# Linear attention's last product on two row halves of TensorE's array, with the loop of TensorE unrolled

## The diff under test

Heads 0 to 7 live in channels 0 to 63 and heads 8 to 15 in channels 64 to 127, and the block-diagonal state is zero between them. After the change each product is made as two: channels 0 to 63 (rows 0 to 63 of the array) with the 72 columns of the first 8 heads, and channels 64 to 127 with those of the last 8. The results of the two halves go to different PSUM banks, where two pixel tiles and two scales lie side by side (4 x 72 columns). VectorE reads the same number of elements in the new order, and its four multiplications a step now cover two tiles and one half each; TensorE waits for them twice a step, not four times. TensorE's loop over batch items is unrolled in the program. The set-up of the state is made half by half; its second part is cut here.

```diff
@@ -52,7 +52,9 @@
 QKV = KINDS * C
 KV = C + 2
 KVE = D + 1
-NUM = C + HEADS
+HALF = C // 2
+HALF_HEADS = HEADS // 2
+NUM = HALF + HALF_HEADS
 TAPS_ROW = 4 * P
 QUADRANT = 32
 
@@ -982,14 +984,15 @@
         q1 = sb("q1", [P, 2, STEP])
         ksum = sb("ksum", [P, 2, B])
         nums = sb("kv_and_ksum", [P, 2, B * NUM])
-        den, den_inv = sb("den", [P, STEP_TILES, 2, HEADS]), sb("den_inv", [P, STEP_TILES, 2, HEADS])
+        HALVES = [slice(g * HALF, (g + 1) * HALF) for g in range(2)]
+        den, den_inv = (sb(name, [P, 2, STEP_TILES // 2, 4, HALF_HEADS]) for name in ("den", "den_inv"))
         att = sb("att", [P, 2, STEP_TILES, 2, C])
         att_t = sb("att_t", [P, 2, 2, STEP])
         att_hi, att_lo = sb("att_t_hi", [P, 2, 2, STEP], F32R), sb("att_t_lo", [P, 2, 2, STEP], F32R)
         result = sb("result", [P, 4, STEP])
         kv1, kv2 = keep["kv1"], keep["kv2"]
         ps_q = bank("ps_q", [P, STEP])
-        ps_n = bank("ps_n", [P, STEP_TILES, 512])
+        ps_n = bank("ps_n", [P, 2, STEP_TILES // 2, 512])
         ps_t = [bank(f"ps_t{s}", [P, STEP_TILES, P]) for s in range(2)]
         ps_p = bank("ps_p", [P, STEP])
 
@@ -1072,13 +1075,15 @@
                     if not past(n, 3):
                         pe.wait_ge(nums_ready, 2)
                     for t in range(STEP_TILES):
-                        if past(n, 3):
-
-                            pe.wait_ge(att_done, STEP_TILES * (n - 3) + t + 1)
+                        if t % 2 == 0 and past(n, 3):
+
+                            pe.wait_ge(att_done, STEP_TILES * (n - 3) + t + 2)
                         for s in range(2):
-                            q = (q2[jn] if s else q1[:, jn % 2, :])[:, t * P:(t + 1) * P]
-                            mm = pe.matmul(ps_n[:, t, s * NUM:(s + 1) * NUM], q, nums[:, s, bass.ds(bn_ * NUM, NUM)],
-                                           start=True, stop=True)
+                            at = (2 * (t % 2) + s) * NUM
+                            for g in range(2):
+                                q = (q2[jn] if s else q1[:, jn % 2, :])[HALVES[g], t * P:(t + 1) * P]
+                                mm = pe.matmul(ps_n[:, g, t // 2, at:at + NUM], q, nums[HALVES[g], s, bn_ * NUM:(bn_ + 1) * NUM],
+                                               start=True, stop=True)
                     mm.then_inc(n_mm, 1)
                 if within(bt, B):
                     pe.wait_ge(att_done, STEP_TILES * (n - 2))
@@ -1091,12 +1096,12 @@
 
 
             for b in range(B):
-                mm = pe.matmul(ps_n[:, b // 3, b % 3 * KV:(b % 3 + 1) * KV], kv2[0:B * KVE, :],
+                mm = pe.matmul(ps_n[:, b // 6, b // 3 % 2, b % 3 * KV:(b % 3 + 1) * KV], kv2[0:B * KVE, :],
                                keep["pw_v"][0:B * KVE, b, :], start=True, stop=True)
             mm.then_inc(spread_mm, 1)
             for j in range(UNROLL):
                 slot(0, j)
-            with pe.Fori(1, B) as b:
+            for b in range(1, B):
                 for j in range(UNROLL):
                     slot(b, j)
             for j in range(LAST):
@@ -1189,10 +1194,10 @@
                                              op0=ALU.add, op1=ALU.add).then_inc(result_done, 1)
                 if within(bn_, B):
                     dve.wait_ge(n_mm, n - 1)
-                    src = ps_n[:, :, 0:2 * NUM].rearrange("p t (s e) -> p t s e", s=2)
+                    src = ps_n[:, :, :, 0:4 * NUM].rearrange("p g t (s e) -> p g t s e", s=4)
                     if past(n, 3):
                         dve.wait_ge(inv_done, n - 2)
-                    dve.tensor_scalar(den[:], src[:, :, :, C:NUM], ATT_EPS, None, ALU.add).then_inc(den_done, 1)
+                    dve.tensor_scalar(den[:].rearrange("p g t s h -> p (g t) s h"), src[:, :, :, :, HALF:NUM].rearrange("p g t s h -> p (g t) s h"), ATT_EPS, None, ALU.add).then_inc(den_done, 1)
                     dve.wait_ge(den_done, n - 1)
                     if past(n, 3):
                         dve.wait_ge(att_done, STEP_TILES * (n - 2))
@@ -1200,26 +1205,37 @@
                     dve.wait_ge(inv_done, n - 1)
                     if past(n, 4):
                         dve.wait_ge(t_mm, n - 3)
-                    for t in range(STEP_TILES):
-                        dve.tensor_tensor(att[:, jn % 2, t].rearrange("p s (h e) -> p s h e", e=D),
-                                          src[:, t, :, 0:C].rearrange("p s (h e) -> p s h e", e=D),
-                                          spread(den_inv[:, t], 3, D), ALU.mult).then_inc(att_done, 1)
+                    for t in range(STEP_TILES // 2):
+                        for g in range(2):
+                            dve.tensor_tensor(att[:, jn % 2, 2 * t:2 * t + 2, :, HALVES[g]].rearrange("p t s (h e) -> p (t s) h e", e=D),
+                                              src[:, g, t, :, 0:HALF].rearrange("p s (h e) -> p s h e", e=D),
+                                              spread(den_inv[:, g, t], 3, D), ALU.mult).then_inc(att_done, 1)
 
 
             sets = kv1[:].rearrange("p (b i e) -> p b i e", i=2, e=KV)
-            dve.tensor_tensor(by_batch[:, 0, :, 0:C], sets[:, :, 0, 0:C], sets[:, :, 1, 0:C], ALU.add)
+            for g, rows in enumerate(HALVES):
+                dve.tensor_tensor(by_batch[rows, 0, :, 0:HALF], sets[rows, :, 0, HALVES[g]], sets[rows, :, 1, HALVES[g]], ALU.add)
             dve.tensor_tensor(ksum[:, 0, :], sets[:, :, 0, C], sets[:, :, 1, C], ALU.add).then_inc(kv_step, 1)
             dve.wait_ge(kv_step, 1)
-            dve.tensor_tensor(by_batch[:, 0, :, C:NUM], spread(mask, 1, B), spread(ksum[:, 0, :], 2, HEADS), ALU.mult).then_inc(nums_ready, 1)
+            for g, rows in enumerate(HALVES):
+                mul = dve.tensor_tensor(by_batch[rows, 0, :, HALF:NUM], spread(mask[rows, g * HALF_HEADS:(g + 1) * HALF_HEADS], 1, B),
+                                        spread(ksum[rows, 0, :], 2, HALF_HEADS), ALU.mult)
+            mul.then_inc(nums_ready, 1)
...
```

More of the change, by code:

```diff
@@ L1214, in _ @@
+            mul.then_inc(nums_ready, 1)
             dve.wait_ge(spread_mm, 1)
             for i, (first, end) in enumerate(KV_PARTS):
-                src = ps_n[:, i, 0:(end - first) * KV].rearrange("p (b e) -> p b e", e=KV)
-                dve.tensor_tensor(by_batch[:, 1, first:end, 0:C].rearrange("p b (h e) -> p b h e", e=D),
-                                  src[:, :, 0:C].rearrange("p b (h e) -> p b h e", e=D), spread(spread(mask, 2, D), 1, end - first), ALU.mult)
+                src = ps_n[:, i // 2, i % 2, 0:(end - first) * KV].rearrange("p (b e) -> p b e", e=KV)
+                for g, rows in enumerate(HALVES):
+                    heads = mask[rows, g * HALF_HEADS:(g + 1) * HALF_HEADS]
+                    dve.tensor_tensor(by_batch[rows, 1, first:end, 0:HALF].rearrange("p b (h e) -> p b h e", e=D),
+                                      src[rows, :, HALVES[g]].rearrange("p b (h e) -> p b h e", e=D),
+                                      spread(spread(heads, 2, D), 1, end - first), ALU.mult)
@@ L1221, in _ @@
             dve.wait_ge(kv_step, 2)
-            dve.tensor_tensor(by_batch[:, 1, :, C:NUM], spread(mask, 1, B), spread(ksum[:, 1, :], 2, HEADS), ALU.mult).then_inc(nums_ready, 1)
+            for g, rows in enumerate(HALVES):
+                mul = dve.tensor_tensor(by_batch[rows, 1, :, HALF:NUM], spread(mask[rows, g * HALF_HEADS:(g + 1) * HALF_HEADS], 1, B),
+                                        spread(ksum[rows, 1, :], 2, HALF_HEADS), ALU.mult)
+            mul.then_inc(nums_ready, 1)
             for j in range(UNROLL):
```

## What the kernel has to compute

```
# first layer: attention along each row of the image, added to x
q, k, v = a @ wq.T + bq, a @ wk.T + bk, a @ wv.T + bv      # per pixel
x = a + softmax(q @ k.T / sqrt(128)) @ v * Wp              # within one row of 64 pixels

# second layer: multi-scale linear attention, 16 heads of 8 channels, twice
qkv = w_qkv @ x                                            # 384 channels
agg = grouped_1x1(depthwise_5x5(qkv), w_pw)                # 384 channels
for ms in (qkv, agg):                                      # 2 x 16 heads
    q, k, v = relu(q), relu(k), v with a column of ones
    kv  = k.T @ v                                          # 8 x 9, over all 4096 pixels
    o   = q @ kv                                           # pixels x 9
    att = o[:, :8] / (o[:, 8:] + 1e-15)
out = x + batchnorm(w_proj @ concat(att))                  # 256 -> 128 channels
```

## Baseline

| | |
|---|---|
| time, median of 3 (lowest, highest) | 1526.58 us (1523.6, 1528.08) |
| span of the profiled execution | 1525.5 us |
| TensorE matmul busy, whole span | 1443.7 us (95%) |
| VectorE, ScalarE, GpSimd busy | 1325.6, 973.1, 490.2 us |
| the third stage | from about 1195 us to the end |
| DMA | 170 GB/s over the span |

### One profiled run, no edit

One profiled execution on the slowest core, in us unless ns is written; L12 is line 12 of the kernel. 1 busy time (PEld: TensorE's weight loads), 2 busy tenths in 40 slices (PEclk: granted clock), 3 DMA queues, 4 the chain that ended last, 5 costly groups with the idle time before them and its releaser, 6 DMA issues. The chain is left out here.

```text
span 1525.5 us, 34807 instructions
## 1 busy us (share of the span) xinstructions
PE 1443.7 (95%) x11127; PEld 1340.2 (88%) x11127; DVE 1325.6 (87%) x2477; ACT 973.1 (64%) x1671; POOL 490.2 (32%) x375
## 2 busy tenths in 40 slices
PE   5999999999996999999999999999999899999998
PEld 4998988898885988899998889999888799999997
DVE  5999999999996999999999999999999566676675
ACT  3666666665664766667686666767766366666664
POOL 4343333333331111011011110101110377777775
PEclk9999999999998999999999999999999899999999
DMA  5556657557567877776666777666662455555552
GB/s 137 155 162 202 196 161 216 176 181 214 157 196 209 198 180 192 199 173 171 163 162 174 191 191 202 165 166 170 160 179 77 145 159 160 157 165 160 157 158 76
DMA packets 265756, 259.75 MB, mean 170 GB/s; under 512 B 13440, under 2 KB 226688, under 8 KB 259584
## 3 DMA queue, kind: packets, MB, share of 16 engines
q1 hardware_dynamic: 265728, 259.40, 61.9%
HBM read 158.69 MB, written 100.66 MB: 170 GB/s over the span
## 5 line engine op out<-in xcount | busy, mean ns | idle before, releaser
L714 PE MATMUL ps_dw<-raw_hi,hankel_hi 128*128 128x256 f32 x1152 | 348.2, 302 | 23.1 <-DVE raw_lo L879 9.6
L716 PE MATMUL ps_dw<-raw_hi,hankel_lo 128*128 128x256 f32 x1152 | 332.0, 288 | 0.0
L715 PE MATMUL ps_dw<-raw_lo,hankel_hi 128*128 128x256 f32 x1152 | 331.7, 288 | 0.0
L714 PEld LDWEIGHTS ps_dw<-raw_hi,hankel_hi 128*128 128x128 f32 x1152 | 220.8, 192 | 32.7 <-issue 32.7
L879 DVE TENSOR_TENSOR raw_lo<-raw_stage,raw_hi 128x256 fp32r<-128x256 f32 x384 | 233.5, 651 | 12.6 <-ACT raw_hi L817 7.9
L817 ACT CAST raw_hi<-raw_stage 128x512 fp32r<-128x512 f32 x192 | 228.4, 1190 | 9.9 <-DMA raw_stage<-raw_qkv 9.9
L715 PEld LDWEIGHTS ps_dw<-raw_lo,hankel_hi 128*128 128x128 f32 x1152 | 220.9, 192 | 0.0
L716 PEld LDWEIGHTS ps_dw<-raw_hi,hankel_lo 128*128 128x128 f32 x1152 | 220.3, 191 | 0.0
L875 DVE TENSOR_TENSOR hankel_lo<-hankel,hankel_hi 128x768 fp32r<-128x768 f32 x192 | 185.3, 965 | 8.5 <-ACT hankel_hi L812 8.5
L1161 POOL TENSOR_TENSOR att_t_lo<-att_t,att_t_hi 128x1024 fp32r<-128x1024 f32 x64 | 151.6, 2368 | 88.1 <-ACT att_t_hi L1134 88.1
L812 ACT CAST hankel_hi<-hankel 128x768 fp32r<-128x768 f32 x192 | 161.5, 842 | 4.2 <-DVE dw_v L949 3.6
(11 more groups left out here) (146 smaller groups left out, 3608.4 us busy)
## 6 DMA issues: line engine op xcount, KB each, us to landing
raw_stage<-raw_qkv SPq DMA_DIRECT2D x48, 1024.0 KB, 8.8
raw_qkv<-raw_stage SPq DMA_DIRECT2D x15, 3072.0 KB, 12.4
hankel<-in_taps SPq DMA_DIRECT2D x96, 292.0 KB, 5.9
hankel<-in_taps SPq DMA_DIRECT2D x96, 290.0 KB, 6.6
x_in<-in_x SPq DMA_DIRECT2D x64, 256.0 KB, 3.5
x_steps<-x SPq DMA_DIRECT2D x64, 256.0 KB, 2.3
q_aggregated<-raw_stage SPq DMA_DIRECT2D x256, 64.0 KB, 2.0
raw_stage<-q_aggregated SPq DMA_DIRECT2D x64, 256.0 KB, 3.4
```

Source lines behind the costliest of these rows:

```text
L714: pe.matmul(out, hankel_hi[k][:, c, at], raw_hi[k][:, c, :, tiles], start=m == 0, stop=False)
L715: pe.matmul(out, hankel_hi[k][:, c, at], raw_lo[k][:, c, :, tiles], start=False, stop=False)
L716: mm = pe.matmul(out, hankel_lo[k][:, c, at], raw_hi[k][:, c, :, tiles], start=False, stop=m == 2)
```

## On the chip

Slower: a run takes 0.89% more time than it did.

The changed kernel takes 1540.07 us (1539.14 to 1542.04) against 1527.33 us for the kernel before in the same rounds: a ratio of 1.0089, 95% interval 1.0075 to 1.0104. It is slower by about 13 us, where 54 us less were forecast. The profiled executions are 1540.2 and 1525.5 us long, 14.7 us apart; the changed kernel's is the longest of its four (1537.3 to 1540.2 us), so its trace shows about 2 us more than the medians do.

A forecast was written before the change was run, and what follows sets the result against it. The prediction took TensorE to bound the last stage: 0.98 us a step saved over 60 steady steps is 59 us, less about 5 us for VectorE, so 1526.6 - 54 = 1472 us, between 1458 and 1516 us.

The forecast's parts named there:

- That TensorE alone sets the beat of the last stage: Last stage, 64 steps: TensorE, busy 100%, sets the 4.93 us beat; GpSimd needs 3.64 us and VectorE 3.40 us.
- That the two row halves run side by side: Last stage's q-by-state product: neighbouring matmuls on different row halves overlap, so 32 passes take 0.98 us.
- The rival that the halves do not overlap: Last stage's product: half passes in sequence, 2.08 us, beat 0.12 us longer, 1534 us; chance of slower 0.07.
- That half the columns make half the pass: Last stage's product: a pass falls from 0.122 us at 144 columns to 0.061 at 72, saving 0.98 us a step.
- The forecast's middle case: Last stage's product: loads share one path, 0.055 us each, 32 take 1.76 us; 0.2 us a step won, 1514 us.
- That nothing else is added to TensorE's stream: Last stage: the product's whole saving shortens the beat, to 3.95 us, with no charge for changes between full and half rows.
- The loop: TensorE's loop over batch items in the last stage: unrolling removes no gap, as the beat has none.
- The 5 us taken back for VectorE: Last stage: about 5 us off the saving, as den, reciprocal and att must fit between products 3 us apart.

## Looking back

### Why the prediction was wrong

The kernel became about 13 us slower (1540.07 against 1527.33 us), where 54 us less were forecast. The main cause: with 72 columns in place of 144 a pass still loads 128 columns of weights, and costs 0.112 us in its rows in place of 0.122. The split therefore won 0.17 us a step and not 0.98, and the change from full-row to half-row matmuls and back, which the forecast had at nothing, cost 0.31 us a step. About 7 us more went with a lower clock at the two ends of the stage.

**That TensorE alone sets the beat of the last stage** was right. It was 100% busy in the stretch from 1300 to 1400 us before and after, with GpSimd at 74% and 71%. The beat, the time from one step's product to the next, was 4.93 us before and 5.06 after.

**That the two row halves run side by side** was right. With the 72-column streams doubled to 144 the product grew only from 1.94 to 2.16 us, and a half-row pass took 0.061 us, half of the 0.122 us of a full-row pass of 144 columns. The rival that the halves do not overlap, which put the time at 1534 us, came near the measured time by a mechanism that is not there; that the two times are near is luck. The Trainium skill, TensorEngine Tiling (Array Packing), Key Properties, says that different tiles can load and multiply in parallel. The traces agree, with 0.061 us a pass on half rows against 0.122 on full ones.

**That half the columns make half the pass** is the step that failed. The forecast knew that the loads keep their width, but priced a pass by its stream alone: 0.122 us for 144 columns and 0.061 for 72, so 32 overlapping passes in 0.98 us, 0.98 us saved a step. With the product made on full rows, its other half padded with zeros, a pass of 72 columns took 0.112 us, against 0.122 with 144. Halving the stream saves 0.010 us of 0.122; doubling the passes and halving them again by overlap is even; so 32 passes take 1.79 us and not 0.98. That the load sets the 0.112 us is shown by the run with the load cut to 64 columns and the stream left at 72, half of the pixels left out: the half-row pass fell from 0.056 to 0.031 us and the kernel to 1489.91 us. That is the main cause of the missing gain. The first stage's attention matmuls, from which the forecast took its 0.03 us, load 64 columns and stream 64, so they could not tell load from stream. The forecast's middle case had the loads in it and gave nearly the right product, 1.76 us, but by a wrong reason (one shared path at 0.055 us a load); with one path at 0.055 us a load the full-row passes of 72 columns would have come 0.055 to 0.061 us apart, and they came 0.112 us apart in a kernel of 1640.06 us. The Trainium skill, TensorE: Matmul & The Clock Gate, LDWEIGHTS, gives a load the time of its columns over 1.2 in ns, whatever the rows; an estimate from it for 128 columns is 0.107 us. As the spacing of passes that load 128 columns this is near the measured 0.112 us; as the length of one load it is not, since the record of a single such load is 0.19 us long in these traces and overlaps its neighbours'.

**That nothing else is added to TensorE's stream** was wrong as well, and it turns the small gain into a loss. Each step now goes from full-row matmuls to half-row ones and back. A second such pair of changes, with no other work added, lengthened the beat from 5.06 to 5.37 us, so a pair costs 0.31 us. Per step: 1.96 - 1.79 = 0.17 us won, about 0.30 lost, a beat 0.13 us longer, over the 60 steps from the fourth product to the last 8 us. With full rows no seam is seen: the next load begins with the running matmul, while at the change to half rows it starts 0.33 us after the last matmul's start. The kernel before already showed this: at the first stage's change from 128 to 64 loaded columns the load began together with its matmul, after 0.25 us in which the load path waited for nothing that the profile shows, and such a gap stands ahead of all 64 changes of this kind (15.7 us in all). The forecast took the overlap from that very row and left the gap out. The Trainium skill, TensorEngine Tiling (Array Packing), Key Properties, says that changing the tiling mode drains TensorE. That fits the late load and the 0.31 us for the pair; no run here separates a drain from a load that merely isn't taken ahead.

**The clock at the stage's ends** was not in the sum. At the start the granted clock returned from half (1.2 GHz) to full (2.4 GHz) at about 1202.9 us before and at about 1218.2 in the changed kernel, whose fourth product started 5.5 us later. At the end the last six projection matmuls ran at half clock, 0.43 us apart in place of 0.23, which is the 1.2 us by which the tail grew. In all 8.0 + 5.5 + 1.2 = 14.7 us, the difference between the profiled executions. What kept the clock down is open. Full rows with 72 columns in the first 8 steps left it at half until about 1221.2 us, so it needs no half rows; with half rows and 144 columns streamed it was back at about 1206.0 us. The end is less regular than the start: with the second pair of changes added, the last projections ran at full clock.

**The loop** was judged rightly: the unrolled loop alone took 1526.77 us, no difference. **The 5 us taken back for VectorE** were not needed: den, reciprocal and att still fitted between two products, and no product of the steady stretch waited for them.

### What to carry to other kernels

Before halving a matmul's columns, ask whether the pass is bound by its stream or by its weight load: here a float32 pass with 128 weight columns cost 0.112 us with 72 columns and 0.122 with 144, so splitting a block-diagonal product doubled the loads and had almost nothing to win. A pass became much cheaper only when both were narrow: 64 columns loaded and 72 streamed took 0.031 us with both row halves at work. Half-row matmuls among full-row ones cost 0.31 us for each pair of changes, so by an estimate from that number they pay only where a run of them wins more than this between two changes; no run here gathered them into longer runs.

### What the runs showed of the hardware that was not expected

- The pass of a float32 matmul took 0.112 us with 128 columns loaded and 72 streamed and 0.122 us with 128 and 144, both on full rows; on half rows 0.056, 0.061 and, with 64 loaded and 72 streamed, 0.031 us a pass with both halves at work. The overlap of the halves was complete in the two cases that were also run on full rows: 0.056 is half of 0.112, and 0.061 half of 0.122.
- A change from full to half rows and back cost 0.31 us, by a run that doubled it.
- In the changed kernel TensorE was busy 13.82 of 14.5 us from 1203 us on and still had half clock all the while (0.50); in the kernel before it was busy 13.42 of 15 us from there on and had full clock.
